# A megakernel's last feed-forward blocks: slots of their steps by a table

## The edit

The fixed distances become a table of slots for each step. Blocks 0 to 20 keep theirs (`USUAL`). Blocks 21, 22 and 23 of each half have tables of their own, given as distances from the block's first slot (336, 352 and 368). For block 21 the down-projections go from slots 394, 398, 402, 406 to 393, 394, 397, 398. For block 22 the last three up-projections go from 404 to 406 to 403 to 405, the down-projections from 410, 414, 418, 422 to 407 to 410. For block 23 the transposes go from 407, 408, 411, 412 to 403 to 406, the up-projections from 415 to 417 and 420 to 422 to 407 to 409 and 411 to 413, the down-projections from 426, 430, 434, 438 to 414 to 417. A half's last step stands in slot 417 instead of 438. The arithmetic is the same. A transpose or a down-projection in a slot without attention probabilities carries a one-column memset on VectorE (the `else` branch of that step); block 21's third and fourth down-projections leave such slots.

```diff
-STATS_AT, RSTD_AT, NEWTON_AT, XN_AT, XNH_AT, XNL_AT = 21, 34, 35, 36, 45, 46
-XNT_AT, UP_AT, GELU_AT, DOWN_AT = (39, 40, 43, 44), (47, 48, 49, 52, 53, 54), 50, 58
+USUAL = dict(stats=(21, 25, 29, 33), rstd=(34,), newton=(35,), xn=(36, 37), xnT=(39, 40, 43, 44), xnh=(45,), xnl=(46,),
+             up=(47, 48, 49, 52, 53, 54), gelu=(50,), down=(58, 62, 66, 70))
+BLOCK_21 = dict(USUAL, down=(57, 58, 61, 62))
+BLOCK_22 = dict(USUAL, up=(47, 48, 49, 51, 52, 53), down=(55, 56, 57, 58))
+BLOCK_23 = dict(stats=(20, 24, 28, 32), rstd=(33,), newton=(33,), xn=(34, 34), xnT=(35, 36, 37, 38), xnh=(38,), xnl=(39,),
+                up=(39, 40, 41, 43, 44, 45), gelu=(42,), down=(46, 47, 48, 49))
 WVO_AT, WVLOAD_AT, TAB_AT, W1_AT, ROWS_AT = 10, 15, 37, 40, 6
 WQHI_AT, WQLO_AT, WQLOAD_AT = (20, 28, 36, 44), (22, 30, 38, 46), (12, 20, 28, 36)
-FIRST, END = -4, SLOTS + 56
+FIRST, END = -4, SLOTS + 34
 NEG = -1.0e30
 NORM = 1.0 / math.sqrt(128.0)
 TABLES = "natural_log_exp_and_others"
...
-def block_at(m, at):
-
-    n = m - at
-    return n // BLOCK if n % BLOCK == 0 and 0 <= n // BLOCK < HBLOCKS else None
+def places(b):
+
+    return {HBLOCKS - 3: BLOCK_21, HBLOCKS - 2: BLOCK_22, HBLOCKS - 1: BLOCK_23}.get(b, USUAL)
+
+
+PLACED = {(step, i, BLOCK * b + at): b for b in range(HBLOCKS) for step, ats in places(b).items() for i, at in enumerate(ats)}
+
+
+def block_at(m, step, i=0):
+
+    return PLACED.get((step, i, m))
 
...
-        b = block_at(m, XNT_AT[i])
+        b = block_at(m, "xnT", i)
...
-        b = block_at(m, DOWN_AT + GROUPS * i)
+        b = block_at(m, "down", i)
...
-        b = block_at(m, UP_AT[k])
+        b = block_at(m, "up", k)
...
-    return FILL[B // HBLOCKS, BLOCK * (B % HBLOCKS) + UP_AT[k]]
+    return FILL[B // HBLOCKS, BLOCK * (B % HBLOCKS) + places(B % HBLOCKS)["up"][k]]
...
-                    sp.wait_ge(fill_read, FILL[0, BLOCK * (HBLOCKS - 1) + UP_AT[5]])
+                    sp.wait_ge(fill_read, fills(HBLOCKS - 1, 5))
...
-                    b = block_at(m, XN_AT + i // 2)
+                    b = block_at(m, "xn", i // 2)
...
-                    b = block_at(m, STATS_AT + GROUPS * i)
+                    b = block_at(m, "stats", i)
```

More of the change, by code:

```diff
@@ L426, in slot @@
                     pool.tensor_tensor(XTL[:, T % 2, :], XTF[:, T % XTF_RING, :], XTH[:, T % 2, :], ALU.subtract).then_inc(xT_low, 1)
-                b = block_at(m, XNL_AT)
+                b = block_at(m, "xnl")
                 if b is not None:
@@ L743, in slot @@
                 s = m - LAG_EXP
-                held, holds = block_at(m - 1, GELU_AT) is not None, block_at(m, GELU_AT) is not None
+                held, holds = block_at(m - 1, "gelu") is not None, block_at(m, "gelu") is not None
                 if s % 2 == 0:
@@ L768, in slot @@
                     A(XTH[:, T % 2, :], XTF[:, T % XTF_RING, :], ACT.Copy).then_inc(xT_high, 1)
-                b = block_at(m, RSTD_AT)
+                b = block_at(m, "rstd")
                 if b is not None:
@@ L776, in slot @@
                     A(RSTD[:, tiles], LV[:, tiles], ACT.Exp, scale=-0.5).then_inc(rstd_guess, 1)
-                b = block_at(m, XNH_AT)
+                b = block_at(m, "xnh")
                 if b is not None:
@@ L780, in slot @@
                     A(XNH[:, :], XN[:, :, :].rearrange("p a b -> p (a b)"), ACT.Copy).then_inc(xn_high, 1)
-                b = block_at(m, GELU_AT)
+                b = block_at(m, "gelu")
                 if b is not None:
@@ L974, in slot @@
                             agg.then_inc(stats_done, 1)
-                b = block_at(m, NEWTON_AT)
+                b = block_at(m, "newton")
                 if b is not None:
```

## What the kernel has to compute

```python
def attn_layer(x, Wqkv, qs, ksc, Wo):      # 16 heads of 64, window 32
    q, k, v = split(x @ Wqkv)
    q = l2norm(q) * qs; k = l2norm(k) * ksc   # then rotary, scaled
    return local_attention(q, k, v) @ Wo
def ffn_layer(x, g, bln, W1, b1, W2, b2):
    xn = layernorm(x) * g + bln
    a, gate = split(xn @ W1 + b1, 2)           # 341 columns each
    return a * gelu(gate) @ W2 + b2
for i in range(6):
    x = attn_layer(shift_tokens(x), ...) + x
    x = ffn_layer(shift_tokens(x), ...) + x
...
x = x + 0.5 * L0_ffn_ref(layernorm(x), ...)   # first half
x = x + L0_attn_ref(layernorm(x), Wq, Wk, Wv) # global attention
x = x + 0.5 * L0_ffn_ref(layernorm(x), ...)   # second half
```

## Baseline

| | us |
|---|---|
| median of 3 runs | 3787.86 |
| lowest, highest | 3782.53, 3793.29 |
| the profiled execution's own time | 3789.99 |
| its span | 3788.2 |
| TensorE busy | 3439.1 (91%) |
| VectorE busy | 2933.5 (77%) |
| ScalarE busy | 2828.0 (75%) |
| GpSimd busy | 2373.4 (63%) |
| mean granted TensorE clock | 0.982 |

### One profiled run, no edit

How to read it: one execution, slowest core, us unless ns; L and a number is a source line. 1 busy time by engine, 2 the same in 40 slices (tenths; PEclk the granted TensorE clock), 3 DMA queues, 4 the chain that set the end, 5 groups by cost and what they waited for, 6 DMA issues and landing times.

```text
span 3788.2 us, 175227 instructions
## 1 busy us (share of the span) xinstructions
PE 3439.1 (91%) x72227; PEld 2588.7 (68%) x72227; DVE 2933.5 (77%) x8369; ACT 2828.0 (75%) x10178; POOL 2373.4 (63%) x3082
## 2 busy tenths in 40 slices
PE   5999999999999999998768999999999999998997
PEld 4776776776777777776446776777776776776774
DVE  6887887887887887786457887887887887887883
ACT  3887887887887887787226887787887887877884
POOL 5775775675675676674006766765765765765662
PEclk9999999999999999999789999999999999999998
DMA  3001001000100100100001001001001001000000
GB/s 84 17 14 28 16 10 31 18 12 23 26 10 20 28 13 20 27 13 9 3 6 37 10 16 29 13 17 28 16 16 28 17 16 27 17 16 10 11 10 16
DMA packets 167544, 73.28 MB, mean 19 GB/s; under 512 B 117720, under 2 KB 164320, under 8 KB 166752
## 3 DMA queue, kind: packets, MB, share of 16 engines
q1 hardware_dynamic: 166752, 62.07, 6.6%
HBM read 35.81 MB, written 1.05 MB: 10 GB/s over the span
## 4 chain that ended last, share of the span: by engine, by line
PE 43%; ACT 27%; issue 13%; POOL 10%; DVE 7%; DMA 0%; SPq 0%; POOLq 0%; DVEq 0%; ACTq 0%
ACT PR L732 13%; PE b_v L640 9%; PE b_out L603 5%; PE b_s L564 5%; POOL QKR L415 4%; PE b_t L532 3%; PE b_qk L490 3%; ACT SQ L741 3%; PE b_pt L518 2%; PE b_qk L627 2%; PE b_s L584 2%; ACT VR L716 2%; ACT GS L785 2%; PE b_qk L492 2%; PE b_qk L491 2%
## 5 line engine op out<-in xcount | busy, mean ns | idle before, releaser
L732 ACT ACTIVATE PR<-b_s,BIAS,RN 128x64 f32<-128x64 f32 x3072 | 1214.9, 426 | 57.6 <-DVE BIAS L873 45.3
L415 POOL TENSOR_TENSOR QKR<-QKC,QKS 128x512 f32<-128x512 f32 x768 | 985.2, 1283 | 15.3 <-DVE QKS L891 12.4
L716 ACT ACTIVATE VR<-b_v 128x512 f32<-128x512 f32 x768 | 479.6, 624 | 584.9 <-PE b_v L640 584.3
L640 PE MATMUL b_v<-WVO,XTF 128*32 128x128 f32 x24576 | 834.3, 275 | 6.5 <-ACT VR L716 3.6
L409 POOL TENSOR_TENSOR PR<-PR,RSUM 128x256 f32<-128x256 f32 x768 | 475.0, 618 | 474.1 <-DVE RSUM L953 473.6
L640 PEld LDWEIGHTS b_v<-WVO,XTF 128*32 128x32 f32 x24576 | 650.1, 110 | 132.4 <-issue 101.2
L732 ACT ACTIVATION_READ_ACCUMULATOR PR<-b_s,BIAS,RN 128x1 f32 x3072 | 698.2, 227 | 0.0
L426 POOL TENSOR_TENSOR XTL<-XTF,XTH 128x128 fp32r<-128x128 f32 x192 | 88.2, 459 | 843.2 <-ACT XTH L768 733.4
L889 DVE TENSOR_TENSOR QKC<-b_qk,TABC 128x512 f32<-128x512 f32 x768 | 527.2, 686 | 80.7 <-ACT SQ L741 57.4
L741 ACT ACTIVATE SQ<-b_qk 128x512 f32<-128x512 f32 x768 | 485.5, 632 | 76.5 <-PE b_qk L492 76.4
L920 DVE TENSOR_REDUCE SS<-SQ 128x8 f32<-128x512 f32 x768 | 517.7, 674 | 0.0
(11 more groups left out here) (140 smaller groups left out, 6053.2 us busy)
## 6 DMA issues: line engine op xcount, KB each, us to landing
WQR<-wqkv SPq DMA_DIRECT2D x48, 256.0 KB, 3.1
XSA<-X SPq DMA_DIRECT2D x384, 32.0 KB
XSA<-X SPq DMA_DIRECT2D x384, 31.8 KB
WVT<-wvt SPq DMA_DIRECT2D x12, 512.0 KB, 4.4
WO<-wo SPq DMA_DIRECT2D x12, 512.0 KB, 5.5
XSA<-X SPq DMA_DIRECT2D x336, 0.2 KB
W<-w SPq DMA_DIRECT2D x12, 341.0 KB, 3.3
W<-w SPq DMA_DIRECT2D x12, 128.0 KB
```

Of the source, the lines that this page charges most:

```text
L415: pool.tensor_tensor(QKR[:, n % QKR_RING, :], QKC[:, n % 2, :], QKS[:, n % 2, :], ALU.add).then_inc(rot_added, 1)
L640: last = mm(VPS[i * WIN:(i + 1) * WIN, w * P:(w + 1) * P], XTF[:, T % XTF_RING, w * WIN:(w + 1) * WIN], WVO[:, i, g, :], start=True, stop= ...
L716: A(VR[:, (s // GROUPS) % 2, s % GROUPS, :], VPS[:, :], ACT.Copy).then_inc(v_ready, 1)
L732: e = A(PR[:, s % 4, :, i, :], S2[:, s % 2, i * KEYS:(i + 1) * KEYS].rearrange("p (a b) -> p a b", a=2), ACT.Exp, bias=BIAS[:, s % 2, i:i ...
```

## Expected

Only each half's tail, a chain through TensorE, VectorE and ScalarE in the second half, could move. 6 less 3.6 gives 2.4 us per half, 4.8 over both; 3787.86 less 4.8 is about 3783 us, range 3776 to 3790.

## Timing with the edit

| | before | after |
|---|---|---|
| median of 20 runs, us | 3788.27 | 3779.73 |
| lowest, highest | 3782.53, 3795.41 | 3770.64, 3787.09 |
| span of the profiled execution | 3788.2 | 3772.8 |
| TensorE busy | 3439.1 | 3438.2 |

What follows compares the result with a forecast made beforehand.

Steps and rivals of the forecast that it cites:

- the hold-up: Tail of each half: block 23's first transpose holds back block 22's fourth up-projection, giving back 0.7 us.
- 6 us less per half for the row of transposes: Tail: block 23's transposes move between block 22's up-projections; 9.13 us to block 23's first up-projection becomes some 3.1.
- 1 us back for block 21's two down-projections among the attention steps: Ahead of the tail: two block 21 down-projections enter busy slots, some 0.9 us each, perhaps 1 us in all.
- 0.6 us for block 22's down-projections: Tail: block 22's down-projections, one in each slot, don't fit wholly into VectorE's copies, giving back 0.6 us.
- 1.3 us for the clock: Tail: if the clock comes back at the same moment, work pulled ahead of it runs slower, some 1.3 us.
- The strongest way to a slower time: Low clock through both halves' last four down-projections, VectorE waiting for shift transfers: about 3790 us; slower by over 0.3%: 0.03.

## Afterwards

### Why the prediction was right, and which of its terms were not

The forecast was 3783 us, 4.8 less than before; measured were 3779.73, 9.8 less by the ratio. Direction and range held, and so did the forecast of a change within 0.3% (0.26% came). The size was half of what came. The working had five terms, told below in us per half: the transposes and block 21's down-projections were near, the hold-up was too small but hidden by a gain that was left out, and the clock was far off.

**The main cause** is the order at the end of each half. Before, the last block's four transposes, the high copy (ScalarE) and the low part (GpSimd) stood behind all up-projections of the block before it, with a down-projection among them, and the last block's own up-projections waited for them. Now three of the four transposes lie between those up-projections, where TensorE waits for VectorE, and only the last stands behind them. The low part of block 23 ends 17.35 us after the last attention addition in place of 22.92, in both halves: 5.57 us each. With matmuls whose results nobody reads put into TensorE's gaps, both kernels had a granted clock of 1.00 up to that point, and the difference was still 5.1 us, so it isn't the clock. With the transposes, high copy and low part moved ahead, and of the rest only one down-projection of block 21, the kernel took 0.9989 of the time before and the low part ended 2.7 to 3.2 us sooner; with block 22's down-projections alone moved it ended 2.1 to 2.5 us sooner, as one of them no longer stood among the transposes; with block 23's statistics and Newton steps put back a slot in the changed kernel it ended 1.1 us later.

- **6 us less per half for the row of transposes:** the mechanism was right, and the size near. From the end of the last read of block 22's up-projections to the end of the low part 7.98 us became 2.32, 5.66 less.
- **0.7 us back, as the first transpose holds up block 22's fourth up-projection:** this price came at about twice its size, and a gain that the prediction had put at nothing hid it. VectorE read the fourth up-projection 1.55 us after the end of the Gelu in place of 0.11, a price of 1.4. But the statistics, and with them Newton steps, normalization and Gelu, came 1.3 us earlier (the Gelu ends at 7.73 to 7.76 us after the last attention addition in place of 9.02), and the prediction had them only as a risk. Together the last up-projection was read at 15.03 us in place of 14.94, 0.1 later. With the statistics put back one slot the first transpose came 1.1 us later; with the statistics at their old slot and block 21's last addition ahead of the Newton steps, as in the kernel with the transposes moved, it came 9.84 instead of 7.52 us after the last attention addition.
- **1 us back for block 21's two down-projections among the attention steps:** near. From the last bias of the scores to the last attention addition 9.11 and 9.10 us became 10.02 in both halves, and with these down-projections put back it was 9.11 again in the first half, 9.67 in the second. That stretch isn't fixed, though: with block 22's down-projections alone moved, and with the gaps of the old order filled, block 21 stood as before and it took 9.9 to 10.0 us, with a granted clock of 0.66 to 0.74 in the 5 to 6 us around its start (in the kernel before and in the changed one it was 1.00 there). Of the two, only the third down-projection lost its memset on VectorE, as its new slot, 397, has attention probabilities; the fourth, in slot 398, still carries one (3728.99 in the second half).
- **0.6 us for block 22's down-projections and 1.3 us for the clock:** this was the term that was mis-sized the most. From the low part to the end the tails took 0.58 us less in the first half and 0.72 more in the second, in the mean 0.1 more, not 1.9. Of the 0.6 us little was there: two down-projections that now stand between block 23's first three up-projections made the distances between these 2.55 and 2.56 us in place of 2.46 and 2.49. For the clock, the prediction let it come back at the same moment as before; it came back 22.6 us after the last attention addition, not 33.1, so block 23's third and fourth up-projections ran at full clock, where before they had run at half. The loss was at the other end: in the second half two of the last four down-projections took 1.65 us in place of 0.94. In the first half two of them had done so before as well.

With the terms as measured the sum is 5.66 - 0.1 - 0.91 - 0.1 = 4.6 us a half, 9.2 over both, which is within the interval of 7.2 to 12.1. Against the forecast's 2.4 us a half, the clock and block 22's down-projections make 1.8 us of the difference, the hidden price 0.6, and the transposes 0.3 the other way. Nothing in the working foresaw that the clock's gain in the middle and its loss at the end would so nearly cancel. The strongest way to a slower time, a low clock through the four closing down-projections and VectorE waiting for shifted tiles at its earlier statistics, came only in part: two of the four, and a wait of 0.44 to 0.46 us. With block 21's last two down-projections put back behind the attention steps all four ran at half clock, and the tails were 2.2 us longer.

The Trainium skill, in "TensorE: Matmul & The Clock Gate", section "What's actually happening", names two clocks, 1.2 and 2.4 GHz, and says that the lower one is the default and activity releases the engine from it. The traces agree: whole stretches of the tails have a granted clock of 0.50 or of 1.00, and it stayed at 1.00 through the second tail of the old order once the gaps were filled, where it had been 0.50 in 3750 to 3760. Filling didn't hold it everywhere: it fell again late in the other three filled tails.

What stays open is how far the clock's return and fall in the tails repeat from run to run. The same order of before gave tails of 44.21 and 42.77 us in one execution, and all but one of the experiments have one execution each. The times up to the end of the low part repeat between the two halves of an execution within 0.02 us in the kernel before and in the changed one, while the rest of the tail took 21.29 and 19.85 us before.

### What to carry to other kernels

Where a software pipeline drains, its slots are empty and only the order of the work on each engine counts: look there for a short chain of small steps standing behind long ones, and lay it into the gaps in which the engine waits anyway. Move the whole feed of such a chain forward with it (here the statistics and the Newton steps, ahead of another block's additions on VectorE), or the engine that takes it early waits for it: the transposes moved without the statistics gave 4.2 us, the whole table 9.8. Read a tail from a fixed event, and up to the point where the orders meet again, since the clock behind it added 1.9 us to a tail in one of the experiments here.

### What the runs showed of the hardware that wasn't expected

- TensorE's clock fell back among the closing down-projections, which came one every 1.3 us: in the changed kernel it was granted 0.96 in 3753 to 3763, with TensorE busy for 5.82 of these 10 us, and 0.50 in 3763 to 3767.3. The four closing down-projections took 0.91 to 0.94 us each or 1.62 to 1.65 each between tails of the same work.
- Filling gaps with matmuls that nobody reads shortened the tails: 44.21 and 42.77 to 39.36 and 37.98 us with the old order, 38.06 and 37.91 to 34.95 and 35.07 with the new.
- GpSimd's four 128x128 normalizations took 3.12 us in the changed kernel and 3.66 where VectorE's update of XO (0.69 us) fell beside them; with the transposes moved that update overlapped them for its last 0.50 us, and they took 3.50. The Trainium skill, in "GPSIMD Engine Reference", section "Specifications", lists GpSimd's SBUF interfaces as shared with VectorE, with contention where VectorE has two SBUF inputs. The trace agrees: the XO update, which reads X and XO, lies inside the longest row. No run moves that update alone.
